# Mixture-of-experts kernel: two rounds of expert tiles drained separately, fill rows stored from ScalarE's queue, w1 loads moved

### Which function is being tuned?

```python
B, S, D_IN, D_H = (8, 512, 128, 128)        # minGRU over x
k = x @ Wz.T + bz;  pre = x @ Wh.T + bh
h = exp(cumulative log-space scan of -softplus(k), -softplus(-k) + log_g(pre))
x = layernorm(x + h[:, 1:])
# top-1 of E = 8 experts, C = 128, H = 256, G = 16, 4096 tokens
logits = (x @ w_red) @ (wg / max(norm(wg), 1e-4)).T
scores, idx = max(softmax(logits)), argmax
o = gelu(x @ W1[idx] + b1[idx]) @ W2[idx] + b2[idx]
x = layernorm(x + o * scores)
```

### What was edited?

TensorE, ScalarE and VectorE go through the pairs round by round: the look-ahead (transposes two pairs ahead, `up` one ahead, copies, scores) stops at the end of a round, and ScalarE and VectorE finish the deviations and normalizations of pairs 0 to 5 before they begin pair 6. The eight stores of fill rows are issued by ScalarE behind its Gelu table load, instead of by SyncE. SyncE stores the spare blank rows later, loads the first row tiles before the last four w1 tiles of the first round, and loads w1 of the second round twelve tiles ahead.

```diff
@@ -25,6 +25,7 @@
 REST = (N + E * (P - 1)) // P - MAIN
 LISTED = [12, MAIN + REST - 12]
 PAIRS = MAIN // 2
+ROUNDS = [(DONE[1] // 2 * r, [DONE[1] // 2, PAIRS][r]) for r in range(2)]
 QUADS = [(q, q + 2) for q in range(0, PAIRS - 2, 2)] + [(PAIRS - 2, PAIRS - 1), (PAIRS - 1, PAIRS)]
 
 
@@ -37,6 +38,9 @@
 WARM = 9
+AHEAD = 12
@@ -244,13 +248,13 @@
             sp.dma_start(router_w[:, :], router_w_d).then_inc(ld_rt, 16)
             for s in range(1, B):
                 sp.dma_start(xT[:, tok(s)], xT_d[:, tok(s)]).then_inc(ld_x[s], 16)
-            sp.wait_ge(blank_ready, 1)
-            sp.dma_start(xs_dram[SPARE:ROWS, :].rearrange("(t p) c -> p t c", p=P),
-                         blank[:, :].unsqueeze(1).to_broadcast([P, SPARE_TILES, W])).then_inc(blank_stored, 16)
             sp.wait_ge(z_done, 2)
             sp.dma_start(b1[:, :], b1_d).then_inc(ld_b1, 16)
             sp.dma_start(w2[:, :, :, :], w2_d.rearrange("e (k p) c -> p e k c", p=P)).then_inc(ld_w2, 16)
             sp.dma_start(b2[:, :], b2_d.rearrange("e c -> (e c)").partition_broadcast(P)).then_inc(ld_b2, 16)
+            sp.wait_ge(blank_ready, 1)
+            sp.dma_start(xs_dram[SPARE:ROWS, :].rearrange("(t p) c -> p t c", p=P),
+                         blank[:, :].unsqueeze(1).to_broadcast([P, SPARE_TILES, W])).then_inc(blank_stored, 16)
 
             def load_w1(i):
                 e = experts_of(ENG.SP, i, 4)
@@ -266,26 +270,25 @@
                 return sum(TB * len(b) for u, b in enumerate(UNITS) if round_of_unit(u) == r)
 
             sp.wait_ge(table_done, 1)
-            for i in range(0, DONE[1], 4):
+            load_w1(0)
+            load_w1(4)
+            sp.wait_ge(scattered[0], 16 * scatters(0))
+            load_rows(0)
+            load_w1(8)
+            load_rows(4)
+            load_rows(8)
+
+            sp.wait_ge(table_done, 2)
+            for i in range(DONE[1], DONE[1] + AHEAD, 4):
                 load_w1(i)
-            sp.wait_ge(scattered[0], 16 * scatters(0))
-            for i in range(0, DONE[1], 4):
-                load_rows(i)
-
-            sp.wait_ge(blank_stored, 16)
-            sp.wait_ge(fill_done, 1)
-            for e0 in range(0, E, 4):
-                at = load_values(ENG.SP, fill[0:1, e0:e0 + 4], SPARE - P, "an expert has at most N rows of its REG")
-                for i in range(4):
-                    sp.dma_start(xs_dram[bass.ds(at[i], P), :], blank[:, :]).then_inc(filled, 16)
-            sp.wait_ge(table_done, 2)
-            load_w1(DONE[1])
             sp.wait_ge(scattered[1], 16 * scatters(1))
             sp.wait_ge(filled, 16 * E)
-            for i in range(DONE[1], MAIN, 4):
+            sp.wait_ge(blank_stored, 16)
+            load_rows(DONE[1])
+            for i in range(DONE[1] + 4, MAIN, 4):
                 load_rows(i)
-                if i + 4 < MAIN:
-                    load_w1(i + 4)
+                if i + AHEAD - 4 < MAIN:
+                    load_w1(i + AHEAD - 4)
 
             with sp.If(rest_used(ENG.SP, sp) > (MAIN - DONE[LAST]) * P):
                 e = experts_of(ENG.SP, MAIN, REST)
@@ -418,18 +421,19 @@
             x_part(7)
             h_part(7)
             rank(3)
-            x_transpose(0)
-            x_transpose(1)
-            up(0)
-            for q in range(PAIRS):
-                if q + 2 < PAIRS:
-                    x_transpose(q + 2)
-                if q + 1 < PAIRS:
-                    up(q + 1)
-                if q % 2 == 0:
-                    pe.wait_ge(table_done, round_of(2 * q) + 1)
-                    e = experts_of(ENG.PE, 2 * q, 4)
-                down(q, e[2 * (q % 2):2 * (q % 2) + 2])
+            for first, end in ROUNDS:
+                x_transpose(first)
+                x_transpose(first + 1)
+                up(first)
+                for q in range(first, end):
+                    if q + 2 < end:
+                        x_transpose(q + 2)
+                    if q + 1 < end:
+                        up(q + 1)
+                    if q % 2 == 0:
+                        pe.wait_ge(table_done, round_of(2 * q) + 1)
+                        e = experts_of(ENG.PE, 2 * q, 4)
+                    down(q, e[2 * (q % 2):2 * (q % 2) + 2])
 
             with pe.If(rest_used(ENG.PE, pe) > (MAIN - DONE[LAST]) * P):
                 e = experts_of(ENG.PE, MAIN, REST)
@@ -512,6 +516,15 @@
                 for i in (2 * q, 2 * q + 1):
                     nc.scalar.activation(y[:, i, :], y[:, i, :], ACT.Identity, bias=nmr2[:, i:i + 1],
                                          scale=rstd2[:, i:i + 1]).then_inc(y_done, 1)
+
+            def fill_up():
+
+                act.wait_ge(blank_ready, 1)
+                act.wait_ge(fill_done, 1)
+                for e0 in range(0, E, 4):
+                    at = load_values(ENG.Activation, fill[0:1, e0:e0 + 4], SPARE - P, "an expert has at most N rows of its REG")
+                    for i in range(4):
+                        act.dma_start(xs_dram[bass.ds(at[i], P), :], blank[:, :]).then_inc(filled, 16)
 
             act.dma_start(xT[:, tok(0)], xT_d[:, tok(0)]).then_inc(ld_x[0], 16)
             act.wait_ge(eps_ready, 2)
@@ -543,23 +556,25 @@
             normalize(6)
             normalize(7)
             nc.scalar.activation(warm_act[:, :], eps[:, :], ACT.Gelu)
+            fill_up()
             LAG = 5
-            copy_xT(0)
-            copy_xT(1)
-            quad_gates(0)
-            for q in range(PAIRS):
-                if q % 2 == 0:
-                    act.wait_ge(table_done, round_of(2 * q) + 1)
-                    e = experts_of(ENG.Activation, 2 * q, 4)
-                gelu(q, e[2 * (q % 2):2 * (q % 2) + 2])
-                if q + 2 < PAIRS:
-                    copy_xT(q + 2)
-                if q % 2 == 1 and q + 1 < PAIRS:
-                    quad_gates((q + 1) // 2)
-                if q >= LAG:
-                    normalize2(q - LAG)
-            for q in range(PAIRS - LAG, PAIRS):
-                normalize2(q)
+            for first, end in ROUNDS:
+                copy_xT(first)
+                copy_xT(first + 1)
+                quad_gates(first // 2)
+                for q in range(first, end):
+                    if q % 2 == 0:
+                        act.wait_ge(table_done, round_of(2 * q) + 1)
+                        e = experts_of(ENG.Activation, 2 * q, 4)
+                    gelu(q, e[2 * (q % 2):2 * (q % 2) + 2])
+                    if q + 2 < end:
+                        copy_xT(q + 2)
+                    if q % 2 == 1 and q + 1 < end:
+                        quad_gates((q + 1) // 2)
+                    if q >= first + LAG:
+                        normalize2(q - LAG)
+                for q in range(end - LAG, end):
+                    normalize2(q)
 
             with act.If(rest_used(ENG.Activation, act) > (MAIN - DONE[LAST]) * P):
                 e = experts_of(ENG.Activation, MAIN, REST)
@@ -965,16 +980,18 @@
             route(3)
             slots(3)
             table(1)
-            for k in range(4):
-                quad_scores(k, 0)
-            for q in range(PAIRS):
-                if q % 2 == 0:
-                    e = experts_of(ENG.DVE, 2 * q, 4)
-                combine(q, e[2 * (q % 2):2 * (q % 2) + 2], next(((2 * a, 2 * b) for a, b in QUADS if b == q), None),
-                        (q + 1) // 2 if q % 2 == 1 and q + 1 < PAIRS else None)
-            a = 0
-            for k in range(9):
-                a = deviation(k, 2 * QUADS[-1][0], MAIN, a, rstd2_done)
+            for first, end in ROUNDS:
+                for k in range(4):
+                    quad_scores(k, first // 2)
+                for q in range(first, end):
+                    if q % 2 == 0:
+                        e = experts_of(ENG.DVE, 2 * q, 4)
+                    combine(q, e[2 * (q % 2):2 * (q % 2) + 2],
+                            next(((2 * a, 2 * b) for a, b in QUADS if b == q and a >= first), None),
+                            (q + 1) // 2 if q % 2 == 1 and q + 1 < end else None)
+                a = 0
+                for k in range(9):
+                    a = deviation(k, *[(2 * a, 2 * b) for a, b in QUADS if b == end][0], a, rstd2_done)
 
             with dve.If(rest_used(ENG.DVE, dve) > (MAIN - DONE[LAST]) * P):
                 e = experts_of(ENG.DVE, MAIN, REST)
```

### What does the profiler show before the change?

One profiled execution on the slowest core, in us unless ns is written; L12 is line 12 of the kernel. 1 busy time (PEld: TensorE's weight loads), 2 busy tenths in 40 slices (PEclk: granted clock), 3 DMA queues, 4 the chain that ended last, 5 costly groups with the idle time before them and its releaser, 6 DMA issues.

```text
span 133.6 us, 2528 instructions
## 1 busy us (share of the span) xinstructions
PE 80.5 (60%) x509; PEld 65.8 (49%) x509; DVE 84.4 (63%) x428; ACT 78.6 (59%) x276; POOL 72.3 (54%) x81
## 2 busy tenths in 40 slices
PE   6889989597699000299950899989498940000000
PEld 2438554383298000199950899979488830000000
DVE  0549989993999792021886058989889989910000
ACT  4076798795786385056760179999699971520000
POOL 4040027287777777787100006878787878777720
PEclk9999999999779975556998569999999995555555
DMA  4895781101111598867983757777763111111100
GB/s 123 243 351 156 203 269 45 49 21 58 47 63 42 127 256 242 177 128 213 110 97 102 172 133 208 195 189 236 190 188 87 36 36 48 44 39 56 39 17 0
DMA packets 17055, 16.81 MB, mean 126 GB/s; under 512 B 2796, under 2 KB 14334, under 8 KB 17040
## 3 DMA queue, kind: packets, MB, share of 16 engines
q1 hardware_dynamic: 14432, 11.86, 36.8%
q0 software_dynamic: 2176, 4.35, 9.7%
q10 hardware_dynamic: 432, 0.44, 1.1%
HBM read 11.24 MB, written 5.66 MB: 127 GB/s over the span
## 4 chain that ended last, share of the span: by engine, by line
SPq 23%; PE 14%; issue 13%; DMA 13%; DVE 12%; POOL 11%; ACT 7%; POOLq 1%; DVEq 0%
SPq L263 10%; SPq L258 7%; POOL rows_by_expert L602 6%; POOL out_dram L606 5%; DMA rows_by_expert<-blank 5%; SPq L221 4%; DMA rows_by_expert<-rows,slot 3%; PE token_banks L328 3%; PE gate_banks L313 3%; DMA router_w<-router_w_dram 3%; DMA xg<-rows_by_expert 2%; PE token_banks L334 2%; SPq L280 2%; PE gate_banks L310 2%; ACT rows L472 2%
## 5 line engine op out<-in xcount | busy, mean ns | idle before, releaser
L606 POOL DMA_INDIRECT out_dram<-y,xg x36 | 36.3, 1009 | 27.3 <-ACT y L513 19.4
L602 POOL DMA_INDIRECT rows_by_expert<-rows,slot x32 | 32.6, 1020 | 23.3 <-DVE slot L759 11.2
L513 ACT ACTIVATE y<-y,nmr,rstd 128x128 f32<-128x128 f32 x36 | 15.5, 486 | 5.6 <-DVE nmr L856 5.6
L359 PE MATMUL gate_banks<-cf,xg 128*128 128x128 f32 x18 | 4.4, 336 | 17.4 <-DMA xg<-rows_by_expert 17.4
L864 DVE SCALAR_TENSOR_TENSOR y<-y,score,xg 128x128 f32<-128x128 f32 x36 | 11.7, 348 | 0.3
L506 ACT ACTIVATE hgT<-token_banks,b 128x128 f32<-128x128 f32 x36 | 10.2, 373 | 2.6 <-PE token_banks L370 2.6
L385 PE MATMUL gate_banks<-w,hgT 128*128 x72 | 11.2, 306 | 0.3 <-ACT hgT L506 0.2
L359 PEld LDWEIGHTS gate_banks<-cf,xg 128*128 128x128 f32 x18 | 2.4, 165 | 18.3 <-DMA xg<-rows_by_expert 9.2
L861 DVE TENSOR_TENSOR y<-gate_banks,b 128x128 f32<-128x128 f32 x18 | 5.5, 317 | 9.3 <-PE gate_banks L385 9.3
L370 PE MATMUL token_banks<-xgT,w1x 128*128 128x128 f32 x72 | 11.2, 307 | 0.0
L313 PE MATMUL gate_banks<-xT,gate_w 128*128 128x512 f32 x16 | 9.2, 658 | 3.2 <-ACT keep L465 3.2
(11 more groups left out here) (125 smaller groups left out, 190.0 us busy)
## 6 DMA issues: line engine op xcount, KB each, us to landing
w1x<-w_dram SPq DMA_DIRECT2D x36, 128.0 KB, 2.9
xg<-rows_by_expert SPq DMA_DIRECT2D x36, 68.5 KB, 2.3
xT<-xT_dram SPq DMA_DIRECT2D x7, 256.0 KB, 6.2
out_dram<-y,xg POOLq DMA_INDIRECT x36
rows_by_expert<-blank SPq DMA_DIRECT2D x8, 68.5 KB
b<-b_dram SPq DMA_DIRECT2D x1, 512.0 KB, 7.1
rows_by_expert<-rows,slot POOLq DMA_INDIRECT x32, 2.6
rows_by_expert<-blank SPq DMA_DIRECT2D x1, 479.5 KB, 8.5
```

What stands on the lines that cost most here:

```text
L513: nc.scalar.activation(y[:, i, :], y[:, i, :], ACT.Identity, bias=nmr2[:, i:i + 1], scale=rstd2[:, i:i + 1]).then_inc(y_done, 1)
L602: nc.gpsimd.indirect_dma_start(out=xs_dram, out_offset=bass.IndirectOffsetOnAxis(ap=slot[:, t:t + 1], axis=0), in_=rows[:, t, :], in_offse ...
L606: nc.gpsimd.indirect_dma_start(out=out_d, out_offset=bass.IndirectOffsetOnAxis(ap=token_of(i), axis=0), in_=y[:, i, :], in_offset=None, bo ...
```

### How fast was the old version?

| | |
|---|---|
| median of 3 runs | 134.28 us (133.88 to 136.61) |
| the profiled execution's own time | 135.5 us |
| its span | 133.6 us |
| granted TensorE clock, mean | 0.823 |
| PE busy | 80.5 us (60%) |
| DVE busy | 84.4 us (63%) |
| ACT busy | 78.6 us (59%) |
| POOL busy | 72.3 us (54%) |
| DMA | 16.81 MB, mean 126 GB/s |

### What did the forecast say?

GpSimd's output stores bound the end: pair 6 copied near 81.5, restart at 96.5, 24 stores at 1.3 us put the last at 126.6, as before. Forecast 133.6 us, between 130.5 and 136.8.

### Did it help?

Run time went up by 4.6%.

The changed kernel took 142.69 us (median of 4, 140.22 to 144.75) against 134.69 us (133.88 to 136.61) for the kernel before beside it; the ratio is 1.046, 95% interval 1.033 to 1.059. The profiled execution took 140.22 us, with a span of 138.4 us; before, its span was 133.6 us.

What follows compares the result with a forecast made beforehand.

Steps and rivals of the forecast that it cites:

- What bounds the end: End of the kernel: GpSimd's 36 output stores, 1.3 us apart; only their start or restart can move the end.
- What the drain removes and adds: First round's end: pair 5 about 2 us behind pair 4, first store near 72; ScalarE copies pair 6 near 81.5.
- about zero: Sum for the whole kernel: earlier first stores, then GpSimd idle until 96.5; last store at 126.6, where it was.
- The failed term: 0.8 us for the first round: First round: w1 loads between row loads add 0.8 us; fill issues hold ScalarE 51.9 to 56.7, where it waited anyway.
- A second term: about 1.5 us from the copy to the restart: Second round: GELUs of pair 11 near 95, and its slot brings the first tile of pair 6 at 96.5.
- Earlier rows and w1 tiles only wait: Both rounds: row and w1 tiles that arrive earlier only wait for ScalarE, so they change nothing in the sum.
- The slow outcome that it named: Issues and row loads drag first round 3 us more than added: restart near 99.5, time 137.5; slower over 2%: 0.15.

Runs made afterwards that it cites:

- the drain alone: Kernel before with only the round-by-round drain, loads and fill stores left where they were; 135.44 us against 135.37 us, ratio 0.988.
- another trace with the same first round: Changed kernel with ScalarE normalizing four pairs behind the GELU in the second round instead of five; 136.89 us against 134.52 us, 1.018 by medians.

### Why was the prediction wrong?

It forecast about no change, 133.6 us and at most 136.8; the kernel takes 4.6% more. The main cause: the eight fill stores, issued from ScalarE as soon as the final counts were known, were in flight with the first row loads. A row load took 5.9 us to land instead of 2.7, and with that the first round ran 4 to 5 us late. Putting the fill stores back on SyncE behind those loads, and changing nothing else, gave 4.1 us of the last store back, counted from the first w1 issue (ratio to before 1.009 instead of 1.046). Over eight kernels traced, the median landing was 4.2 to 7.1 us in the four with the fill stores beside the loads, and 2.5 to 2.7 us in the four without.

- **What bounds the end: right.** It said that GpSimd's 36 output stores, 1.3 us apart, end the kernel, and that the change moves their start, or their restart. From the restart to the last store there are 23 steps of 1.29 us, 29.6 us, in the changed kernel, and as many when normalizing one pair earlier in the second round went with a restart at 99.5 instead of 101.9 and a last store at 129.1 instead of 131.6.
- **What the drain removes and adds: right in kind.** It said that pair 5 would follow pair 4 by 2 us instead of waiting for rows of pair 6, and that the normalizations of the first round would hold ScalarE's copy of pair 6, leaving GpSimd idle. Pair 5 followed by 1.7 us, the copy came directly behind the normalizations, and GpSimd idled 9.7 us. The first store was forecast near 72 and came at 77.0. The balance of "about zero" holds for the drain alone, with loads and stores left as they were: 0.988 (0.977 to 1.000).
- **The failed term: 0.8 us for the first round.** The prediction priced the fill stores by ScalarE's time to issue them, 4.8 us from 51.9 in which ScalarE waited anyway, and added 0.8 us with the w1 loads between row loads. The issues began at 49.77, while ScalarE was still normalizing, and ended at 54.3, well before the first transposes at 57.7; they cost ScalarE nothing. What cost was the traffic, eight stores of 68.5 KB in flight with the row loads, which the sum put at nothing. The GELUs of pair 0 were 4.1 us late and those of pair 4 5.0 us; the copy of pair 6 came at 85.5 instead of the forecast 81.5, and these 4.0 us are most of the 5.0 by which the last store (131.6) missed its forecast (126.6).
- **A second term: about 1.5 us from the copy to the restart.** It gave 15 us from the copy of pair 6 to the first normalized tile of that pair in GpSimd's hands; 16.4 us were measured. GELUs of pair 11 began 13.35 us behind the copy, for 13.5 forecast. The 1.5 us from there to the store were too few; 3.1 were measured. Between those GELUs and the normalization of pair 6 ScalarE's order has the copy of pair 13 and the score gates of two pairs (0.8 us, 99.9 to 100.7), and the store starts 1.3 us after its normalization does (100.68 and 101.94; 79.40 and 80.69 before). Faster pacing of the stores, 1.29 for 1.315 us, gave 0.5 us back.
- **"Earlier rows and w1 tiles only wait" for ScalarE: right for the second round, wrong for the first.** The w1 loads among the row loads cost a smaller share: with all rows of the first round ahead of them the last store came 0.8 us earlier, and the ratio was 1.026 instead of 1.046.
- **The slow outcome that it named** (first round 3 us later than added, restart 99.5, 137.5 us) is what happened: the copy of pair 6 was 4.0 us late, and the restart came at 101.9 in an execution of 140.2 us. It was given a chance of 0.15, and it named row loads beside issues, though not the stores' traffic. The price of one row load's landing time under a second stream of stores was the thing to doubt.
- **Slips that change nothing.** The 4.8 us of the fill issues stand against 5.35 in the row on record (4.5 were measured on ScalarE). A restart at 99.5 gives by the prediction's own sum 136.5 us and not 137.5. And its 133.6 is a span, while an execution's time was 1.9 us longer than its span (135.5 for 133.6).

TensorE's clock is not a second cause. Its mean in the traces fell from 0.823 to 0.793 of full speed; 0.50 is the level of 1.2 GHz and 1.00 that of 2.4 GHz. Before, the clock was 0.50 from 52 to 60 us, 0.72 from 60 to 64 and 1.00 from 64 to 72. In the changed kernel TensorE was busy for 0.7 of the 8 us from 52 to 60, waiting for rows, and the clock stayed at 0.50 up to 66: a consequence of the late rows, and a part of what they cost (from the GELUs of pair 0 to those of pair 4 it took 9.7 us instead of 8.8). Behind the drain TensorE had stood idle from 77.5 to 85.9 and then ran at 0.50 up to 90; but with the drain alone it ran at 0.50 from 76 to 84 and nothing was lost.

Why neither half shows this alone: with the old order TensorE waited for rows of pair 6 until 74.1 anyway, and the kernel with only the loads and stores moved, its pair 4 6.7 us late, still had pair 5's GELUs at 76.6 and took 134.2 us (135.4 before). The drain took that slack out of the schedule: pair 5 no longer waits, and ScalarE, VectorE and then GpSimd's restart stand in one chain behind the first row loads, so a late round passes through to the end.

The Trainium skill, in "DMA: Bandwidth & Descriptors", section "Issuing engines are not separate DMA queues", says that DMAs started by ScalarE, SyncE or GpSimd run on the same 16 engines and interleave, so that a second issuing engine saves only the time to issue. The runs agree that traffic of one issuing engine delays that of another: with the stores on ScalarE's queue but issued behind the first round, the loads landed in 2.5 us, and with the stores beside them in 5.9 us.

Only in part settled: the remaining 1.4 us (of the 5.5 us between the drain alone and the changed kernel). The traces place it at the w1 loads among the row loads of the first round: with the fill stores back on SyncE, TensorE waited 1.26 us for the rows of pair 2, which it didn't with the drain alone, and the copy of pair 6 came 2.2 us later; in the second round 0.8 us came back. These are differences between single traces and small beside their spread. The longer look-ahead of w1 and the later spare rows were not tried by themselves. How far the delay varies is open too: another trace with the same first round had row loads of 4.2 us and its copy of pair 6 0.6 us earlier. Nor was a place for the fill stores found that delays neither round: issued behind pair 5's GELUs the kernel still took 3.4% more than before, as ScalarE lost 3.3 us in its own issuing and the rows of the second round were issued 8.4 us later than in the changed kernel.

### What carries over to other kernels?

Moving stores to an idle engine's queue frees issue time, which is often not the scarce thing; look at which loads are in flight where the stores will now land, and price them by landing time. Taking a wait out of a pipeline also takes away the slack that hid other delays: when two changes are made together, ask whether one lives in the idle time that the other removes. For an engine that only streams the last stores, look for the gap in its row, and count everything in program order up to the instruction that refills it.

### What did the runs show of the hardware?

Queue issues of ScalarE ran ahead of its compute instructions, so the rule that every engine runs its instructions in order does not hold between the two: in the changed kernel the first fill store was issued at 49.77, between normalizations that ended at 51.3 and stand ahead of it in the program.

With the fill stores in flight the DMA share was higher while less was moved. Stretches of 4 us from 52 us on, kernel before and then changed kernel (us, busy of PE, PEld, DVE, ACT and POOL, granted clock of TensorE, DMA share, GB/s):

```profile
52.00:56.00 4.00, 0.20 (x1) 0.23 (x2) 0.00 (x0) 0.00 (x0) 3.08 (x4) 0.50 0.87 211
56.00:60.00 4.00, 3.89 (x18) 3.43 (x18) 0.89 (x4) 2.05 (x8) 3.08 (x4) 0.50 0.70 141
60.00:64.00 4.00, 4.00 (x28) 4.00 (x27) 1.18 (x5) 2.52 (x10) 3.08 (x4) 0.72 0.73 200
```

```profile
52.00:56.00 4.00, 0.00 (x0) 0.00 (x0) 0.00 (x0) 0.79 (x2) 3.08 (x4) 0.50 0.89 156
56.00:60.00 4.00, 0.66 (x2) 0.29 (x2) 0.00 (x0) 0.37 (x1) 2.92 (x4) 0.50 1.16 120
60.00:64.00 4.00, 2.73 (x12) 2.44 (x13) 0.89 (x4) 1.53 (x6) 2.94 (x4) 0.50 1.05 287
64.00:68.00 4.00, 4.00 (x23) 4.00 (x22) 0.21 (x2) 2.02 (x8) 0.88 (x1) 0.58 1.08 224
```

From 56 to 60 us the share is 1.16 at 120 GB/s, where before it was 0.70 at 141 GB/s; from 60 to 64 us 1.05 went with 287 GB/s. A share over 1 cannot be busy time of the engines alone: it must count the time of packets that were in flight together. So a full DMA share is no sign of bandwidth used, and here it went with row loads of 68.5 KB that took twice as long to land.

The clock (the number before the DMA share) behind the drain, changed kernel and then the drain alone:

```profile
84.00:88.00 4.00, 2.07 (x9) 2.07 (x10) 0.89 (x4) 2.60 (x8) 3.08 (x4) 0.50 0.73 187
```

```profile
80.00:84.00 4.00, 2.36 (x11) 2.36 (x12) 0.89 (x4) 2.45 (x9) 3.09 (x4) 0.50 0.76 205
```
